# Both ends of an attention stage: stores waited for by its loads, and the next stage's first rows prepared inside it

**Profile.** How to read it: one execution, slowest core, us unless ns; L and a number is a source line. 1 busy time by engine, 2 the same in 40 slices (tenths; PEclk the granted TensorE clock), 3 DMA queues, 4 the chain that set the end, 5 groups by cost and what they waited for, 6 DMA issues and landing times. The chain is left out here.

```text
span 2517.8 us, 51887 instructions
## 1 busy us (share of the span) xinstructions
PE 2410.5 (96%) x14316; PEld 2044.0 (81%) x14316; DVE 2013.0 (80%) x8829; ACT 1722.1 (68%) x2267; POOL 1400.2 (56%) x914
## 2 busy tenths in 40 slices
PE   7999999999859999999999999999999987999999
PEld 6888888787638888888888888888888866888888
DVE  6777777777648999999999999999999974666675
ACT  5454545454458899989999999999999953434342
POOL 3224242333468888888888888888888840000000
PEclk9999999999979999999999999999999998999999
DMA  4356574747771111341112511125211101121121
GB/s 127 82 161 166 146 183 130 193 125 199 188 222 50 51 50 50 100 150 50 50 50 67 183 50 50 50 58 162 80 50 50 50 21 57 59 67 58 59 65 42
DMA packets 222991, 239.52 MB, mean 95 GB/s; under 512 B 34784, under 2 KB 167904, under 8 KB 222944
## 3 DMA queue, kind: packets, MB, share of 16 engines
q1 hardware_dynamic: 222944, 238.96, 33.5%
HBM read 142.30 MB, written 96.60 MB: 95 GB/s over the span
## 5 line engine op out<-in xcount | busy, mean ns | idle before, releaser
L1660 ACT ACTIVATE relus<-zp 128x1024 f32<-128x1024 f32 x512 | 513.1, 1017 | 28.4 <-PE zp L1547 24.1
L1817 DVE MAX8 cand<-sc 128x8 f32<-128x32 f32 x4096 | 401.6, 184 | 0.1
L1777 POOL TENSOR_TENSOR u<-u,relus 128x1024 f32<-128x1024 f32 x127 | 306.0, 2409 | 18.2
L1772 POOL TENSOR_TENSOR u<-u,relus 128x1024 f32<-128x1024 f32 x127 | 305.5, 2405 | 18.2
L1769 POOL TENSOR_TENSOR u<-u,tie 128x1024 f32<-128x1024 f32 x127 | 306.0, 2409 | 10.6
L1547 PE MATMUL zp<-ik,iq 128*128 128x512 f32 x1024 | 280.5, 406 | 29.1 <-POOL tie L1753 21.8
L1667 ACT ACTIVATE relus<-relus,iw 128x1024 f32<-128x1024 f32 x256 | 295.3, 1154 | 12.2
L1531 PE MATMUL op<-v,pTh 128*128 128x256 f32 x1024 | 295.4, 288 | 0.1
L1533 PE MATMUL op<-v,pTh 128*128 128x256 f32 x1024 | 287.3, 281 | 0.0
L1532 PE MATMUL op<-v,pTl 128*128 128x256 f32 x1024 | 287.2, 280 | 0.0
L1547 PE MATMUL zp<-ik,iq_odd 128*128 128x512 f32 x1024 | 278.7, 404 | 3.2 <-ACT relus L1660 3.2
(11 more groups left out here) (214 smaller groups left out, 6679.8 us busy)
## 6 DMA issues: line engine op xcount, KB each, us to landing
iq<-iq_scratch SPq DMA_DIRECT2D x64, 256.0 KB, 3.8
qT<-qT_scratch SPq DMA_DIRECT2D x64, 256.0 KB, 2.6
kT<-kT_scratch SPq DMA_DIRECT2D x64, 256.0 KB, 4.6
iq_odd<-iq_scratch SPq DMA_DIRECT2D x64, 256.0 KB, 3.7
v<-v_scratch SPq DMA_DIRECT2D x32, 512.0 KB, 6.0
xaa<-in_x SPq DMA_DIRECT2D x16, 512.0 KB, 3.4
xra<-in_x SPq DMA_DIRECT2D x16, 512.0 KB, 6.3
csa<-in_cs_t SPq DMA_DIRECT2D x16, 512.0 KB, 6.2
```

What stands on the lines that cost most here:

```text
L1660: act.activation(relus[:, head, keys], zp[:, n % 2, :], ACT.Relu).then_inc(relu_set, 1)
L1772: pool.tensor_tensor(u[:, keys], u[:, keys], relus[:, 2, keys], ALU.add).then_inc(pool_step, 1)
L1777: pool.tensor_tensor(u[:, keys], u[:, keys], relus[:, 1, keys], ALU.add).then_inc(u_set, 1)
L1817: n = step(dve.max(ranks[:, g, :], quads[:, g // (BLOCK // GRP), g % (BLOCK // GRP), :, :]))
```

**Starting point.**

| what | value |
| --- | --- |
| time before, median of 3 | 2521.64 us (2520.17 to 2522.27) |
| the profiled execution: its time, its span | 2519.64 us, 2517.8 us |
| TensorE busy in the span | 2410.5 us, 96% |
| VectorE, ScalarE, GpSimd busy | 2013.0, 1722.1, 1400.2 us |
| TensorE busy between 1500 and 1600 us, in attention | 100.00 of 100 us |
| GpSimd busy between 1500 and 1600 us | 85.66 of 100 us |
| TensorE busy between 729 and 749 us | 14.10 of 20 us |
| TensorE busy between 2090 and 2104 us | 2.27 of 14 us |
| granted clock, 709 to 729 and 2104 to 2124 us | 0.77, 0.91 |

**Computes.**

```python
# x: (4, 2048, 256) f32; E = 8 experts, hidden 1024, top 64 of 2048 keys
x = x + 0.5 * ffn(layernorm(x))
x = x + attention(layernorm(x))
x = x + 0.5 * ffn(layernorm(x))

def ffn(x):                      # only the last expert, scaled by its router weight
    probs = softmax(x @ Wr.T)
    h = gelu(x @ W1[-1] + b1[-1])
    return (h @ W2[-1] + b2[-1]) * probs[:, -1:]

def attention(x):
    Q, K, V = split(x @ w_qkv.T + b_qkv); Q, K = rope(Q), rope(K)
    iq, ik, iw = index queries (4 heads of 64), index keys, index weights
    index = sum_h relu(iq_h . ik) * iw_h
    keep = the 64 largest of index, for each query
    return softmax(Q K^T / 16 over keep) @ V @ w_o.T + b_o
```

**Patch.** The last group's stores of queries and keys go out on ScalarE's DMA queue, the others stay on SyncE's; the low part of the last keys is made on VectorE. The waits for the stores of the first stage move from the end of its block to ahead of the first query and key loads of attention. The weighted index sum of the first tile is made on VectorE alone, without ScalarE's weighting. At attention's end the first 512 rows of the last stage are loaded, normalised, transposed and split in the steps of the last tiles, and the wait for attention's stores moves into the last stage. kT, v and qT are allocated last.

```diff
+        with ExitStack() as rest:
+            w.xn = sb(rest, nc, "xn_turned", [P, RT, D])
+            w.x2t = sb(rest, nc, "x2t", [P, D])
+            w.st = sb(rest, nc, "st_first", [P, RT, 6])
+            w.mv = sb(rest, nc, "mv_first", [P, RT, 2])
+            w.ve = sb(rest, nc, "ve_first", [P, RT])
+            w.rstd = sb(rest, nc, "rstd_first", [P, RT])
+            w.tp = psum(rest, nc, "tp_shared", [P, DC, GR])
+            w.xa = f32(w.iq[:].rearrange("p a h q -> p (a h q)")).rearrange("p (r d) -> p r d", r=RT)
+            w.xTh, w.xTl = (w.ik[:, part * DC * GR:(part + 1) * DC * GR].rearrange("p (c n) -> p c n", c=DC)
+                            for part in range(2))
+            for name in ("xa_loaded", "stats", "rstd_set", "xn_set", "xT_done", "xTh_set", "xTl_set"):
+                w.signals[name] = sem(rest, nc, name + "_c")
+            w.x2_stored = sem(rest, nc, "att_x2_stored")
+            attention_phase(nc, d, w)
+            ffn_phase(nc, d, w, "c", d.x2, d.out)
...
+        q_stored, k_stored, i_stored, v_stored = w.stored
...
-            store_projected(NG - 1)
-            sp.wait_ge(q_stored, NG * 2 * DC * 16)
-            sp.wait_ge(k_stored, NG * 2 * DC * 16)
-            sp.wait_ge(i_stored, NG * (4 * DC + 2) * 16)
-            sp.wait_ge(v_stored, NG * 3 * 16)
+            store_i(NG - 1)
+            store_v(NG - 1)
...
+            def last_queries_and_keys():
+
+                act.wait_ge(ql_set, 2 * NG - 1)
+                for part, t in enumerate((qh, ql)):
+                    for c in range(DC):
+                        act.dma_start(d.qT[NT - RT:NT, :, part, c, :].rearrange("t p q -> p t q"),
+                                      f32(t[:, 0, c, :]).rearrange("p (t q) -> p t q", t=RT)).then_inc(q_stored, 16)
+                act.wait_ge(ql_set, 2 * NG)
+                for part, t in enumerate((qh, ql)):
+                    for c in range(DC):
+                        act.dma_start(d.kT[part, c, :, ROWS - GR:ROWS], f32(t[:, 1, c, :])).then_inc(k_stored, 16)
...
-            projected_high(NG - 1)
+            rotated_high(NG - 1, 0)
+            rotated_high(NG - 1, 1)
+            values_high(NG - 1)
+            last_queries_and_keys()
...
-            projected_low(NG - 1)
+            index_low(NG - 1)
+            rotated_low(NG - 1, 0)
+            values_low(NG - 1)
...
+            def last_keys_low():
+                dve.wait_ge(qh_set, 2 * NG)
+                dve.wait_ge(ql_set, 2 * NG - 1)
+                dve.tensor_tensor(ql[:, 1, :, :], rot[:, 1, :, :], f32(qh[:, 1, :, :]), ALU.subtract).then_inc(ql_set, 1)
...
-            load_xa(0)
+            load_xa(1)
+            sp.wait_ge(w.x2_stored, NT * 16)
             load_xr(0)
-            load_xa(1)
...
-            transposes(0, xn, xn_set, tp, xT_done)
...
-            split_high(0, tp, xT_done, xTh, xTh_set)
...
-            inverse_std(0, stats, mv, ve, rstd, rstd_set)
...
-            dve.wait_ge(xa_loaded, 16)
-            row_stats(0, xa, st, mv, stats)
-            normalise(0, xa, mv, rstd, rstd_set, stats, xn, xn_set)
-            split_low(0, tp, xTh, xTh_set, xTl, xTl_set)
-            clear_steps()
...
+        kT = buf("kT", [P, 2, DC, SEQ], FP32R)
+        v = buf("v", [P, 2, TB, D], FP32R)
+        qT = buf("qT", [P, 2, 2, DC, P], FP32R)
+
+        zp = [w.tp[:].rearrange("p c n -> p (c n)"), bank("zp_odd", [P, HALF])[:]]
...
+            def load_first_rows():
+                sp.wait_ge(x2_stored, RT * 16)
+                sp.wait_ge(z_done, (NT - 1) * NU)
+                sp.dma_start(w.xa, d.x2[0:GR, :].rearrange("(r p) d -> p r d", p=P)).then_inc(xa_loaded, 16)
...
+                if j == TB - 1 and last:
+                    load_first_rows()
...
+            load_iq(1, 1)
+            sp.wait_ge(q_stored, NG * 2 * DC * 16)
+            sp.wait_ge(k_stored, NG * 2 * DC * 16)
+            sp.wait_ge(i_stored, NG * (4 * DC + 2) * 16)
+            sp.wait_ge(v_stored, NG * 3 * 16)
             load_q(0, 0)
             load_k(0, (0, 1))
-            load_iq(1, 1)
...
-            sp.wait_ge(x2_stored, NT * 16)
...
+                if isinstance(i, int) and i == 0:
+                    pe.wait_ge(const_set, 7)
...
+            def first_transposes():
+                pe.wait_ge(relu_set, NT * NU)
+                for r in range(RT):
+                    pe.wait_ge(xn_set, r + 1)
+                    for c in range(DC):
+                        ins = pe.transpose(w.tp[:, c, r * P:(r + 1) * P], w.xn[:, r, c * P:(c + 1) * P], w.ident[:])
+                        if r == RT - 1:
+                            ins.then_inc(xT_done, 1)
...
-            pe.wait_ge(const_set, 7)
...
+            first_transposes()
...
+                if isinstance(i, int) and i == 0:
+                    return
...
+                if isinstance(i, int) and i == 0:
+                    act.wait_ge(const_set, 7)
...
+            def first_high():
+                for c in range(DC):
+                    act.wait_ge(xT_done, c + 1)
+                    act.activation(w.xTh[:, c, :], w.tp[:, c, :], ACT.Copy).then_inc(xTh_set, 1)
...
-            act.wait_ge(const_set, 7)
...
+            first_high()
...
-                    pool.wait_ge(weighted, i * 4 + half * 2 + 1)
+                    pool.wait_ge(weighted, (i - 1) * 4 + half * 2 + 1)
...
-            weigh(0, 0, halves=(1,))
             weigh(1, 1)
             with pool.Fori(1, NT // 2) as pair:
                 weigh(2 * pair, 0)
                 weigh(2 * pair + 1, 1)
+            pool.wait_ge(stats, RT)
+            pool.tensor_tensor(w.ve[:], w.mv[:, :, 1], w.epsilon[:], ALU.add).then_inc(pool_step, 1)
+            pool.wait_ge(pool_step, 1)
+            pool.tensor_tensor(w.rstd[:], w.ve[:], w.mhalf[:], ALU.pow).then_inc(rstd_set, 1)
+            pool.sem_clear(pool_step)
...
-            def weigh_first_half():
-                keys = slice(0, HALF)
+            def weigh_first_tile():
                 dve.wait_ge(const_set, 7)
...
+                n = 0
+                for half in range(2):
+                    keys = slice(half * HALF, (half + 1) * HALF)
+                    dve.wait_ge(relu_set, UNITS.index((3, half)) + 1)
+                    dve.memset(dve_gate[:, half:half + 1], 0.0)
+                    dve.scalar_tensor_tensor(u[:, keys], relus[:, 3, keys], iw[:, 0, 3:4], tie[:],
+                                             ALU.mult, ALU.add).then_inc(first_step, 1)
+                    n += 1
+                    dve.wait_ge(first_step, n)
+                    if half > 0:
+                        dve.tensor_scalar(u[:, keys], u[:, keys], TIE * HALF * half, None, ALU.add).then_inc(first_step, 1)
+                        n += 1
+                        dve.wait_ge(first_step, n)
+                    dve.wait_ge(relu_set, UNITS.index((2, half)) + 1)
+                    dve.scalar_tensor_tensor(u[:, keys], relus[:, 2, keys], iw[:, 0, 2:3], u[:, keys],
+                                             ALU.mult, ALU.add).then_inc(first_step, 1)
+                    n += 1
+                    dve.wait_ge(first_step, n)
+                    dve.wait_ge(relu_set, UNITS.index((1, half)) + 1)
+                    dve.scalar_tensor_tensor(u[:, keys], relus[:, 1, keys], iw[:, 0, 1:2], u[:, keys],
+                                             ALU.mult, ALU.add).then_inc(u_set, 1)
+
+            def first_rows():
+                dve.wait_ge(xa_loaded, 16)
+                last = [step(dve.bn_stats(w.st[:, r, :], w.xa[:, r, :])) for r in range(RT)]
+                for r in range(RT):
+                    dve.wait_ge(dve_step, last[r])
+                    dve.bn_aggr(w.mv[:, r, :], w.st[:, r, :]).then_inc(stats, 1)
+                dve.wait_ge(rstd_set, 1)
+                dve.wait_ge(stats, RT)
+                for r in range(RT):
+                    dve.tensor_scalar(w.xn[:, r, :], w.xa[:, r, :], w.mv[:, r, 0:1], w.rstd[:, r:r + 1],
+                                      ALU.subtract, ALU.mult).then_inc(xn_set, 1)
+
+            def first_low():
+                for c in range(DC):
+                    dve.wait_ge(xTh_set, c + 1)
+                    dve.tensor_tensor(w.xTl[:, c, :], w.tp[:, c, :], f32(w.xTh[:, c, :]),
+                                      ALU.subtract).then_inc(xTl_set, 1)
...
+                if isinstance(i, int) and i == NT:
+                    first_rows()
...
+                if isinstance(i, int) and i == NT:
+                    first_low()
...
-            weigh_first_half()
+            weigh_first_tile()
...
```

More of the change, by code:

```diff
@@ L51, with __init__ @@
 class Tensors:
-    pass
+    def __init__(self):
+        self.signals = {}
 def sb(ctx, nc, name, shape, dt=FP32):
@@ L103, in macaron_kernel @@
         w.iw_loaded = [sem(outer, nc, f"att_iw{parity}_loaded") for parity in range(2)]
+        w.stored = [sem(outer, nc, f"{name}_stored_a") for name in ("q", "k", "i", "v")]
         with ExitStack() as proj:
@@ L117, in macaron_kernel @@
```

(59 more changed lines are left out.)

**Forecast.** TensorE was taken as busy throughout attention, so borders are worth its idle time there: start about 16 us, end net 8.5 us, about 1 us of clock, 25 us off in sum, giving 2497 us, range 2488 to 2508.

**Effect.** The edit saved 0.83% of the run time.

The changed kernel takes 2499.85 us, median of four (2497.55 to 2502.40), against 2520.90 us (2519.62 to 2522.27) for the kernel before on the same chip. The ratio is 0.9917, with a 95% interval of 0.9899 to 0.9934: 21 us off, 0.83%. On another occasion it took 2499.31 us against 2522.63, ratio 0.9907 (0.9892 to 0.9923).

What follows compares the result with a forecast made beforehand.

Steps and rivals of the forecast that it cites:

- the end: Attention's end: border 13.4 us shrinking to about 1.5, less 3 to 3.5 us of delay; net 8.5 us.
- TensorE's start of attention 12 to 12.5 us earlier: Border into attention: stores split over two queues, no wait for GpSimd's constants; TensorE starts near 696.5 instead of 709.00.
- The first tile's scores 4 us sooner after that start: First tile's index scores on VectorE alone: about 16.5 us after TensorE's start instead of 20.8, 4 us better.
- The whole start 16 us: Attention's start: earlier TensorE start and faster first scores move the whole pipeline, together about 16 us.
- The loops stay as they are: Steady loops: unchanged, with their 20 us per tile.
- The border at the end shrinks to 1.5 us: Last output to the last stage's first matmul: 13.4 us shrinks to about 1.5 us with operands ready.
- A delay of 3 to 3.5 us in the last tile from the preparation: Attention's end: VectorE statistics and normalisation, transposes and copies before the last exponential delay it by 3 to 3.5 us.
- About 1 us from a shorter low clock in the last stage: After attention's end: a shorter spell at the low clock gives about 1 us more.
- The strongest way to a slower kernel that had been named: Moved buffers, split banks, shifted code slow 60 loop tiles by 0.5 us each: 30 us, 2527 us; slower: chance 0.04.

Runs made afterwards that it cites:

- the first comparison: First timing of the changed kernel with the second half of the first tile's index sum on GpSimd: 2501.01 us, 1.2 us above the changed kernel.

**Why the time came out as forecast, and which steps did not.**

The forecast was 2497 us, 25 us off, within 2488 to 2508; measured were 2499.85 us, 21 us off. The time came this close partly by luck: the start of attention was forecast at 16 us and left 9.1 at tile 60, the end was forecast at 8.5 us and 1 us of clock, and gave 13.0 with 2.7 us that nobody had forecast. The main cause is what was named: at both borders of attention TensorE stood still for work and waits that could be moved, and in between it is busy all the time, so that most of what a border gives is kept. Attention's first scores came 12.5 us sooner, and the gap between its last output and the last stage's first matmul shrank from 13.40 to 0.82 us. With the start's part alone (the stores, the waits for them and the first tile's sums) the kernel took 2511.06 us, and with the end's part alone (the last stage's first rows prepared inside attention) 2508.54, against 2520.31 for the kernel before; 9.3 and 11.8 us, which add up to the whole. The steps, one by one:

**TensorE's start of attention 12 to 12.5 us earlier: wrong, it was 7.65 us.** This is the step that failed most. It took ScalarE's queue to work beside SyncE's at no cost to either. In the kernel before the DMA engines were already busy with the last stores (a share of 1.07 from 693 to 701.3 us); with both queues at work SyncE's four stores of the low index queries took 5.68 us to issue and not 2.64, and SyncE was through at 700.70 instead of the forecast 694.69. With all stores on SyncE again, and the waits for them still in attention, the kernel took 2497.93 us, no more than with two queues. The 7.65 us divide like this. From the first index store to the block's end it was 20.6 us before (686.01 to 706.65), 16.0 with one queue and the waits moved, and 14.85 with two: 4.65 us for the moved waits, 1.1 for the second queue. TensorE then waited 2.35 us for GpSimd's constants (706.65 to 709.00) and now 0.19 after the block's end: 2.15 us. The first stage itself was 0.3 us later.

**The first tile's scores 4 us sooner after that start: right, 4.8 us** (20.8 to 16.0). With the second half of the sum on GpSimd again they took 20.8 us once more. That kernel took 4.2 us more than the changed one when both were timed together (2503.53 against 2499.31), and 1.2 more in the first comparison; in the traces tile 0's output came 3.4 to 4.9 us later after TensorE's start. What it is worth in the time is known to 1 to 4 us.

**The whole start 16 us: wrong in size.** It was 12.5 us at the first scores and 13.6 at tile 0's output. Then 1.7 us were lost by tile 2: between the outputs of tiles 1 and 2 it took 24.9 us at a granted clock of 0.93, where the kernel before took 23.3 us at 1.00. The kernel with the end alone, whose start is the old one, has 24.9 us at 0.93 there too, so this is not the start's doing; and with all stores on SyncE's queue it was 23.4 us at 1.00, so the new layout (moved tiles, split PSUM banks, shifted code) doesn't bring it each time. It goes with the clock, and why the clock fell in most of these kernels stays open.

**The loops stay as they are: not quite.** A tile of attention takes 20.91 us and not 20.87, 2.8 us in all between the outputs of tiles 2 and 60 (11.9 to 9.1 us ahead). A group of the last stage takes 25.32 us and not 25.51, 2.7 us gained from its first store to its fifteenth. All kernels that were run with the new layout have both, 20.91 to 20.95 and 25.25 to 25.35, whichever part of the change was undone. So the cause is most likely in what they share, the moved tiles, the split PSUM banks or the shifted code; these were not tried apart. The two nearly cancel.

**The border at the end shrinks to 1.5 us: right, 0.82 us.** It was 13.40 us between the last output and the last stage's first matmul.

**A delay of 3 to 3.5 us in the last tile from the preparation: wrong, it was 1.8 us, and the total of 3.6 us came near by luck.** From the output of tile 61 to that of tile 63 it takes 32.5 us and not 28.9. Of this the preparation makes 1.0 us on VectorE ahead of the last masks (statistics and normalisation, forecast at 4.5 us where 3.28 were free) and 0.8 us ahead of the last exponential. The forecast had 1.97 us of transposes and 1.1 us of copies there; with the excess on VectorE its terms add up to 4.3 us and not 3 to 3.5. In the trace the eight transposes took 1.04 us (the 1.97 were read at a granted clock of 0.50) and ended at 2069.91 us, beside the last mask and its maximum (2069.97), so only the copies held up the exponential. With the end's part alone the preparation costs the same 1.0 and 0.8 us. The other 1.8 us go with the clock: the last 12 logits matmuls took 5.25 us and not 3.97, and the stretch from the exponential to the output 14.06 us at a granted clock of 0.76 and not 13.51 at 0.87. With the start's part alone, where nothing is prepared inside attention, the last two tiles took 31.3 us, and these 12 matmuls 5.46 us, all at 1.2 GHz (0.63 us for a matmul that takes 0.40). With the end's part alone they took 2.99 us at the full clock, and the two tiles 29.6 us with all the preparation in them. In all four traces TensorE had stood still for 1.6 us shortly before, waiting for ScalarE's comparison of the scores with the top 64; in three of them the clock fell 1.1 to 1.5 us after it had started again, and in the kernel with the end alone it did not. By the Trainium skill, "TensorE: Matmul & The Clock Gate", section "Part 1: The HAM clock gate", TensorE has a half-rate and a full-rate state and a block that watches its activity chooses; the traces agree as far as the two levels go. Why the same stop was followed by a low stretch in three kernels and not in the fourth no run here shows.

**About 1 us from a shorter low clock in the last stage: low by one.** Of its first group 1.9 us were gained (from 17.5 to 19.4 us ahead), some 0.2 us of it the loop's own gain per group: its matmuls ran at 0.40 us from the first on, where nine had taken about 0.63 before.

In all: 9.1 us ahead at tile 60, less 4.2 us in the last three tiles, plus 12.6 us at the border, 1.9 in the first group and 2.7 in the others: 22.1 us between the two profiled spans.

The strongest way to a slower kernel that had been named, a steady loop slower by 0.5 us per tile, did occur, at a tenth of that size.

**What to carry to other kernels.**

Between two stages where the bottleneck engine stands still, list what holds it, one item at a time: the landing of stores, their issue, constants of another engine, the first operands; each is worth only what the next item leaves. A wait for stores belongs ahead of the first load that reads them, and that move was most of what the stores gave here, while a second issuing queue gave 1.1 us at the border, where the DMA engines were busy all the time with one queue already, and nothing in the kernel's time. When work is put into the idle time of a chain that ends a stage, price it by the same kernel without it, and compare the two at the same granted clock: here the same 12 matmuls took 2.99 us at the full clock and 5.46 at half of it.

**What the runs showed that was not expected.**

Issuing is not free of the other queue: with another queue at work the same four stores took 4.86 to 5.68 us to issue in five traces, and 2.64 to 2.65 us in three without it.

In the last tile the work put into it counts no more than the clock it meets: 1.8 us for the whole preparation, 2.5 us between the extremes of one group of 12 matmuls. The last two tiles show it: 31.3 us without the preparation where the logits met a granted clock of 0.50, 29.6 us with it where they met 1.00.

Executions of one kernel differ by up to 6.5 us (the changed kernel 2495.11 to 2501.58 us when it was timed again, the kernel before 2519.22 to 2525.05 beside it), so that a single execution of each can misjudge a difference of 4 us. The distance between two events of one trace was steadier: from TensorE's start to tile 0's output it was 71.3 to 73.1 us in the four traces with the first sums on VectorE, and 76.1 to 76.2 in the two with half of them on GpSimd.
